# Head-weight products as two column tiles, and a latent projection moved ahead of the masks

### What is the reference?

```python
q = (q_lat @ q_b_w).reshape(b, s, H, QKD).transpose(0, 2, 1, 3)     # q_lat: 192 ranks, H = 32
q_nope, q_pe = (q[..., :NOPE], q[..., NOPE:])                       # 128 and 64
kv = (rmsnorm(kv_lat, kv_a_norm_w) @ kv_b_w)...                     # kv_lat: 64 ranks
k_nope, v = (kv[..., :NOPE], kv[..., NOPE:])
scores = (einsum('bhqd,bhkd->bhqk', q_nope, k_nope) + einsum('bhqd,bhkd->bhqk', q_pe, k_pe)) * QKD ** (-0.5)
...
_, topk_idx = jax.lax.top_k(idx_scores, TOPK)                       # 128 keys of 1024 for each query
scores = jnp.where(topk_mask & causal, scores, -jnp.inf)
attn = jax.nn.softmax(scores, axis=-1)
```

### What does the change do?

In `products`, the matmul of a head's first 128 ranks becomes two, each with 64 columns of weights and each writing its own half of the output partitions. The projection latent.2 is placed ahead of the masks in TensorE's and in ScalarE's order. It writes bank 3, that of the value products, and no longer waits for the rotation of rope.2; the first value product, and rope.3 and latent.3, wait accordingly.

```diff
 PE_ORDER = items("""
-    rope.2 mask.0 mask.1 mask.2 score.0 mask.3 score.1 mask.4 turn.0 mask.5 score.2 latent.2 turn.1 turn.2 score.3
+    rope.2 latent.2 mask.0 mask.1 mask.2 score.0 mask.3 score.1 mask.4 turn.0 mask.5 score.2 turn.1 turn.2 score.3
...
 ACT_ORDER = items("""
-    mask.0 mask.1 mask.2 exp.0 mask.3 mask.4 turn.0 exp.1 latent.2 exp.2 mask.5 turn.1 high.2 turn.2 turn.3 exp.3
+    latent.2 mask.0 mask.1 mask.2 exp.0 mask.3 mask.4 turn.0 exp.1 exp.2 mask.5 turn.1 high.2 turn.2 turn.3 exp.3
...
-        CB, PB = (6, 6, 7, 7), (7, 1, 7, 7)
+        CB, PB = (6, 6, 3, 7), (7, 1, 7, 7)
...
                 for h in range(BH):
-                    mm(ps[:, WCB[b % 2][0], h * KVR:(h + 1) * KVR], w[:, h, 0:P], w[:, h, QR:QR + KVR])
+                    for a in range(2):
+                        half = slice(a * KVR, (a + 1) * KVR)
+                        mm(ps[half, WCB[b % 2][0], h * KVR:(h + 1) * KVR], w[:, h, half], w[:, h, QR:QR + KVR])
...
                 elif b == 3:
-                    pe.wait_ge(s_cf, 3)
+                    pe.wait_ge(s_rot, 6)
                 project(PB[b], pairw[:, b % 2]).then_inc(s_pe, 1)
...
                 if b == 1:
                     pe.wait_ge(s_cf, 1)
-                elif b:
-                    pe.wait_ge(s_rot, 2 * b + 2)
+                elif b == 3:
+                    pe.wait_ge(s_rot, 8)
                 project(CB[b], Wc[:, b % 2]).then_inc(s_c, 1)
...
                     if i:
                         pe.wait_ge(s_on, i)
+                    else:
+                        pe.wait_ge(s_cf, 3)
```

### Where does the old version spend its time?

The page is one execution under the profiler, slowest core; times in us unless marked ns, Lnnn a source line. Parts: engine busy times, 40 slices in busy tenths (PEclk is TensorE's granted clock), DMA queues, the critical chain, the costliest instruction groups (busy, mean ns, idle before and its releaser), DMA issues.

```text
span 194.5 us, 4097 instructions; the slowest of 8 cores (192.2 to 194.5 us)
## 1 busy us (share of the span) xinstructions
PE 175.3 (90%) x1455; PEld 138.4 (71%) x1455; DVE 152.0 (78%) x365; ACT 128.0 (66%) x280; POOL 49.3 (25%) x54
## 2 busy tenths in 40 slices
PE   0259879999999999989899899999999999999993
PEld 0136448998888999966233689898987897789662
DVE  2595763526999999999999746988799799989753
ACT  2134544216888276959989889799986877478610
POOL 8000000000000062199899265551800000000000
PEclk9999999999999999999999999999999999999999
DMA  5999982999998029989533030000000000000001
GB/s 164 200 327 292 352 298 64 306 391 335 292 297 317 20 32 302 239 313 270 228 120 126 27 107 19 0 2 3 3 2 0 3 0 0 5 0 3 2 3 54
DMA packets 7668, 26.83 MB, mean 138 GB/s; under 512 B 1248, under 2 KB 2528, under 8 KB 6496
## 3 DMA queue, kind: packets, MB, share of 16 engines
q1 hardware_dynamic: 7648, 26.56, 43.0%
HBM read 26.17 MB, written 0.39 MB: 137 GB/s over the span
## 4 chain that ended last, share of the span: by engine, by line
PE 80%; ACT 9%; DMA 5%; DVE 2%; issue 2%; SPq 1%; ACTq 0%
PE ps L956 69%; PE ps L1194 9%; DMA wearly<-in_wown 5%; ACT Qh L496 2%; ACT treg L496 2%; ACT ireg L619 1%; PE ps L981 1%; ACT treg L614 1%; PE ps L1214 1%; DVE Sm L899 1%; ACT Wc L496 1%; DVE pairw L940 0%; SPq L311 0%; DVE m L862 0%; ACT treg L660 0%
## 5 line engine op out<-in xcount | busy, mean ns | idle before, releaser
L496 ACT ACTIVATE treg<-ps 128x384 f16<-128x384 f32 (+4 forms) x56 | 26.8, 501 | 9.5 <-PE ps L1194 6.1
L899 DVE CUSTOM_DVE_ANT_0 Sm<-ps,xreg 128x128 f32<-128x128 f32 (+7 forms) x32 | 24.0, 752 | 6.3 <-PE ps L956 4.5
L660 ACT ACTIVATE treg<-Sm,nmax 128x128 f32<-128x128 f32 (+7 forms) x32 | 24.7, 772 | 4.3 <-PE ps L1194 3.7
L922 DVE TENSOR_TENSOR treg<-ps,treg 128x384 f16<-128x384 f32 (+3 forms) x48 | 25.8, 546 | 1.3 <-ACT treg L496 1.2
L1194 PE MATMUL ps<-ident,treg 128*128 128x128 f32 x144 | 22.5, 277 | 0.2 <-ACT treg L660 0.2
L956 PEld LDWEIGHTS ps<-Vhl,treg 128*128 128x128 f16 x432 | 17.3, 98 | 5.5 <-issue 4.4
L956 PE MATMUL ps<-Vhl,treg 128*128 128x64 f16 x432 | 19.7, 193 | 0.5 <-DVE On L907 0.5
L867 DVE MAX8 top<-acc 128x8 f32<-128x1024 f32 x16 | 19.6, 1226 | 0.5
L869 DVE MATCH_REPLACE8 acc<-top,acc 128x1024 f32<-128x1024 f32 x16 | 19.3, 1209 | 0.0
L956 PE MATMUL ps<-KTh,Qh 128*128 128x512 f32 (+3 forms) x48 | 19.1, 398 | 0.0
L956 PE MATMUL ps<-KTl,Qh 128*128 128x512 f32 (+3 forms) x48 | 17.7, 369 | 0.0
(11 more groups left out here) (176 smaller groups left out, 355.7 us busy)
## 6 DMA issues: line engine op xcount, KB each, us to landing
ireg<-in_iqw SPq DMA_DIRECT2D x4, 1024.0 KB, 16.5
hreg<-in_headw SPq DMA_DIRECT2D x4, 1024.0 KB, 10.6
ireg<-in_vow SPq DMA_DIRECT2D x5, 576.0 KB, 10.9
spare<-in_vow SPq DMA_DIRECT2D x5, 576.0 KB, 14.0
xreg<-in_x SPq DMA_DIRECT2D x4, 512.0 KB, 9.3
pairw<-in_pairw SPq DMA_DIRECT2D x4, 512.0 KB, 12.3
hreg<-in_vow SPq DMA_DIRECT2D x3, 576.0 KB, 6.7
xreg<-in_WbT SPq DMA_DIRECT2D x1, 1024.0 KB, 13.8
```

The lines of the kernel that those rows point to most:

```text
L496: return nc.scalar.activation(out, in_, ACT.Copy)
L660: nc.scalar.activation(Pr[i % 2][:, 0:n], Sm2[i % 2][:, 0:n], ACT.Exp, bias=nmax[:, i:i + 1], scale=-1.0, accum_out=den[:, i:i + 1]).then_ ...
L899: V.tensor_tensor_reduce(Sm2[i % 2][:, 0:n], src, mrep[:, mask_at(b):mask_at(b) + n], -SCALE, 3.0e38, ALU.add, ALU.min, nmax[:, i:i + 1]). ...
L922: V.tensor_tensor(PTl[:, n % NBUF, 0:nb * P], ps[:, BANK["turn", n], 0:nb * P], PTh[:, n % NBUF, 0:nb * P], ALU.subtract).then_inc(s_lo, 1)
```

### How fast was the old version?

| what | value |
|---|---|
| median of 3 runs (lowest, highest) | 196.95 us (196.31, 197.17) |
| the profiled execution: time, span of its slowest core | 196.34 us, 194.5 us |
| busy share of TensorE, VectorE, ScalarE, GpSimd | 90%, 78%, 66%, 25% |
| granted TensorE clock, mean of each core | 0.998 to 1.000 |
| products of batches 0 and 1 on TensorE (64 records) | 68.69 us, for 5.06 us |
| products of batches 2 and 3 (64 records) | 80.93 us, for 5.05 us |

### Did it help?

Run time went up by 2.2%.

The change makes the kernel 2.2% slower: 200.97 us (200.96 and 200.98) against 196.63 us, ratio 1.0222 with a 95% interval of 1.0196 to 1.0249. Executions in which one die showed a much lower granted clock than the other are left out of the 200.97 us and of every ratio in this text: four of six after (212.69 to 213.08 us) and one of six before (218.73 us; the 196.63 us is the median of all six, and the other five lie between 196.12 and 197.17).

What follows compares the result with a forecast made beforehand. TensorE was taken to bound the kernel from the second tile's transposes (115.82 us) to the end. The moved projection's 1.79 us less 0.65 gained moves the end by about +1.15, to 198.1 us, range 196.4 to 199.1.

Steps and rivals of the forecast that it cites:

- the first mechanism: TensorE's order around the masks: latent.2 ahead of them delays masks, scores, exponential and turn.1; end about +1.15 us.
- The saving of the narrow records: Products of each batch: 32 narrow records replace 16 wide ones, taking 1.25 us; saves about 0.65 a batch, 2.6 in all.
- Little of the saving reaches the end: ScalarE behind the products: its next work needs queries GpSimd finishes at 86.66 us, so it gains only about 0.65 us.
- The masks come 1.79 - 0.65 = 1.15 us later: TensorE behind rope.2: latent.2 takes 1.79 us, less 0.65 gained; scores, masking, exponential and turn.1 come later too.
- the latent copy on ScalarE may add 0.2: ScalarE's order: the latent copy now runs ahead of the masks' copy and may add 0.2 us.
- the wait ahead of turn.1 stands empty: TensorE between score.2 and turn.1: latent.2 filled this wait, leaving 0.16 us; after the move nothing fills it.
- TensorE's work behind the second tile's transposes is the same: TensorE behind the wait before turn.1: unchanged work, so the end moves by about +1.15 us.

### Why was the prediction wrong?

The forecast was 198.1 us, slower by 1.15 than the 196.95 us then known; measured were 200.97 us, slower by 4.34 than 196.63. The direction and the first mechanism held; a second cause was missing, and on the slowest core it weighs more than the first (3.28 us against 1.32).

**The main cause of the measured outcome.** Two things. First, latent.2, a projection of 1.79 us on TensorE, had stood where TensorE waited for the second tile's exponential. Ahead of the masks it delays the masks, the scores and that exponential, and the old place stands empty: the wait ahead of the second tile's transposes (turn.1) grew from 0.16 to 1.93 us, and the stretch from the start of rope.2 to that of rope.3 from 10.17 to 12.23 us. With the move alone, which took 199.76 us, this stretch is 12.23 us at full clock too. Second, TensorE's granted clock falls to 0.5 after waits of 1.9 to 2.2 us, which both halves of the change lengthen or create, and a fall takes 1.4 to 1.7 us where nothing absorbs it. With matmuls that compute nothing put into these waits, the changed kernel took 198.58 us instead of 200.97, and the clock was 0.997 or more on every core. With the column tiles alone and their two waits filled the same way, it took 196.50 us, as much as the kernel before (196.57).

**The saving of the narrow records, put at 0.65 us a batch and 2.6 in all: mis-sized.** Of a batch's 32 records on TensorE, 16 had 128 columns of weights ("wide") and 16 had 64 ("narrow"); the change makes 48 narrow ones of them. The forecast split the 2.53 us of a batch into 119 ns a wide record and 39 a narrow one. Two batches take 3.02 us in place of 5.06, so 31 ns a record and 1.02 us a batch, 4.1 in all. The 6 and 16 records counted in equal windows do not give that split (by themselves they would give 115 and 43 ns). In shorter windows, on core 4 of the kernel before, the wide records of batch 0 start 109 ns apart (68.69 to about 70.32 us), the first narrow one about 0.22 us behind the last of them, the narrow ones 31 ns apart (to about 71.00), and the next wide one 0.14 us later. So both kinds were rated too slow, and the longer steps at each change between them, which the tiles remove, were spread over the records. The Trainium skill ("TensorEngine Tiling (Array Packing)", "Key Properties") says that different tiles can load weights and multiply in parallel, and that a change of the tiling mode drains the engine. The trace agrees with the first: a record every 31 ns, where the shortest of their weight loads is recorded with 132 ns. The longer steps are in line with the second; no run here isolates it. Almost none of the saving was on the path; whether a smaller one would have left waits too short for the clock to fall is not shown.

**Little of the saving reaches the end, since the stage behind the products gains only about 0.65 us: right.** ScalarE's next work waits for queries that GpSimd rotates in a rhythm set by the top-k. It began at 86.70, 17.90 us behind the start of the products at 68.80; before it was 87.32 - 68.69 = 18.63. The stretch from the products to rope.2 shrank by 0.74 us on the cores where no fall hit the third value product (40.01 to 39.27), and by 0.72 with the tiles alone.

**The masks come 1.79 - 0.65 = 1.15 us later, the latent copy on ScalarE may add 0.2, and the wait ahead of turn.1 stands empty: right.** The stretch from rope.2 to rope.3 is 2.06 us longer, which is 1.79 for the projection and 0.27 more. The latter lies between mask.0 and mask.3 on TensorE (1.07 us instead of 0.78), where mask.3 writes the bank that the mask.0 copy reads. On ScalarE that copy now begins at 114.16 us, behind the latent copy of 113.67: 0.74 us behind mask.0, where it was 0.32 before. After the earlier start of rope.2 that leaves 2.06 - 0.74 = 1.32 us, within the 1.15 to 1.35 that these terms of the forecast add up to.

**TensorE's work behind the second tile's transposes is the same, so the end moves by about 1.15 us: the step that failed.** The work was the same, but the clock was not. The forecast took the granted clock of 0.998 to 1.000 for granted, though its own account made TensorE's waits longer: the matmuls of 4.1 us that it took away left waits of up to 2.2 us ahead of the key transposes and 2.1 us ahead of the third value product (one of the early products of value and output weights), where 0.59 and 0.58 stood before, and the move left the 1.93. Where the clock fell ahead of the key transposes, at about 84 us, it cost nothing: on core 1 the transposes took 3.15 us instead of 1.94, ScalarE was not yet ready for them, and the stretch to rope.2 was still 39.27 us. Ahead of the third value product, at about 95 us, it cost 1.68 us (40.95 against 39.27), and behind the wait ahead of turn.1, at about 119 us, 1.58 (13.81 against 12.23). The slowest core of the profiled execution had both of the costly ones:

| term, slowest core | us |
|---|---|
| column tiles, at full clock | -0.74 |
| wait opened by the move | +2.06 |
| clock, at about 95 us | +1.70 |
| clock, at about 119 us | +1.58 |
| later start of this core's products | +0.11 |
| sum; spans 199.2 - 194.5 | +4.71; +4.7 |

The Trainium skill ("TensorE: Matmul & The Clock Gate", "HAM oscillation — how this bites in real kernels") describes the mechanism: waits between bursts of matmuls return the clock to half, and each time the next burst starts slow. The trace agrees, in waits of 1.93 to 2.2 us, on some cores and not on others.

**A free fall spares a costly one.** In the profiled execution of the changed kernel, five cores waited 2.17 to 2.20 us ahead of the key transposes. All five lost the clock there at next to no cost (39.27 to 39.32 us from the products to rope.2). As the transposes and what follows took longer, only 0.39 to 0.58 us were left of the next wait. On the other three the last batch's head weights came 0.42 to 0.84 us late, so they waited only 1.29 to 1.71 us and kept the clock. All three then waited 2.08 or 2.09 us ahead of the third value product, and lost it where it cost 1.7 us. With the tiles alone, one of the six cores 0 to 5 lost the clock at the first of these waits and was spared the second; of the five others, four lost it at the second.

**Not settled.** With the tiles alone, one core keeps its clock after a wait of 2.08 us and its neighbour loses it after the same wait; why isn't told by these records. Nor is the fall tied to the moment at which TensorE resumes. If the clock steps from 1.00 to 0.50, the mean of 0.81 in the window from 95 us puts the step at about 95.6 on core 3 of the changed kernel, 1 us behind the resumption at 94.65. With the tiles alone, a mean of 0.74 in the window from 93 us puts it at about 93.5 on core 4, just ahead of the resumption at 93.61 (both are estimates). In single profiled executions the fall hit three of eight cores in the wait ahead of the second tile's transposes with the move alone, and two of eight with both halves.

### What carries over to other kernels?

Work of TensorE that stands in one of its waits is free, and moving it ahead of the work that ends the wait costs its full length (1.79 us here, and 0.27 more). Making TensorE faster where another engine sets the pace only makes its waits longer, and waits of about 2 us, as here, can cost more than was gained, since the matmuls behind them may run at half clock: the tiles alone took 4.1 us of work from TensorE, and the kernel took 197.2 us instead of 196.57. So when a forecast makes a wait longer, look at its new length and at what follows it; where something must follow at full speed, put matmuls into that wait; here even ones that compute nothing gained 2.4 us. They cost time where they no longer fit: 0.81 us on a core whose weights came late.

### What did the hardware show that was not expected?

A wait of about 2 us was enough for the granted clock to fall to 0.5: after 2.08 us on core 0 with the tiles alone, after 1.95 us on core 1 with the move alone. The profiled execution of the kernel before shows no fall; its longest wait of TensorE from the products to rope.3 is 0.88 us. A fall took 1.4 to 1.7 us, or nothing where the matmuls behind it were not awaited. Behind five waits of 1.02 to 1.71 us ahead of the key transposes, in the profiled executions of the changed kernel and of the tiles alone, there was no fall.

Float32 matmuls with 64 columns of weights, alternating between the two halves of the array, followed one another every 31 ns a record, in place of 109 ns for those with 128 columns and the same 64 moving columns: twice the number of records in little more than half the time. At each change between the two kinds in the kernel before, the step was longer, 0.22 and 0.14 us.
